# Routing of an eight-expert block: choices in pieces, bf16 slot tables, earlier second routing, later expert loads

## What was changed

The choosing of the two best experts is cut into four pieces of four tiles each, run after tiles 6, 10, 14 and 18 (first sequence) and 22, 26, 30 and 31 (second sequence); a gate product that opens a new group of four waits for the read of the group before. The slot tables are made of bf16 one-hots and five bf16 columns of values (tile number, partition, and the weight split in three) in place of f32 ones and two f32 columns; `finish` puts them together. The second sequence's ranks, weights and places are made before item 0's result is weighed, its one-hots after the results of items 0 to 3, its tables after items 1 to 4 and its slots after item 4 (before: item 6). The biases of the experts, eight rows, are loaded ahead of expert 4's weights, and the weights of experts 6 and 7 wait until 30 of the 32 output tiles are multiplied. `place` has the same instructions with other semaphore values.

```diff
-TABLE_AT = {4: (0, 1), 5: (2, 3, 4, 5), 6: (6, 7)}
+CHOOSE_AT = {4 * p + 6 + (NT if n else 0): (n, p) for n in range(2) for p in range(4 - n)}
+
+TABLE_AT = {1: (0, 1), 2: (2, 3), 3: (4, 5), 4: (6, 7)}
...
-RT_D, RT_M, RT_WT, RT_POS, RT_E, RT_OH, RT = 4, 10, 31, 37, 42, 42, 77
+RT_E, RT_OH, RT = 40, 40, 94
+OH = 6
+NV5 = 5 * NJ
+CH = 10
...
-    ball8 = at("ball8", [64, HID], BF16, SC + 26624)
...
-    spare = place_at("spare", [128, HID], BF16)
+    ball8 = place_at("ball8", [64, HID], BF16)
     borow = place_at("borow", [64, HID], BF16)
...
+            self.C = [own(f"rC{i}_", [128, 4 * NEXP * NEXP]) for i in range(2)]
+            self.val = own("rval", [128, 2 * NT, 5], BF16)
+            self.iota = own("riota", [128, 128], BF16)
+            self.oh = [own(f"roh{i}_", [128, 4, 128], BF16) for i in range(2)]
+            self.rhs = [own(f"rrhs{i}_", [128, 4, 5, NJ], BF16) for i in range(2)]
+            self.oj = [own(f"roj{i}_", [128, 4, NJ], BF16) for i in range(2)]
-            self.oh = [b[:, 0:512].rearrange("p (a q) -> p a q", a=4) for b in self.B]
-            self.rhs = [b[:, 512:824].rearrange("p (a v j) -> p a v j", a=4, v=2) for b in self.B]
-            self.oj = [b[:, 824:980].rearrange("p (a j) -> p a j", a=4) for b in self.B]
...
+            if u and u % 4 == 0:
+                t.wait_ge(v_ch, 4 * CH * n + CH * (u // 4 - 1) + 1)
...
         def ranks(n):
-            t.wait_ge(v_rt, RT * n + RT_M)
+            t.wait_ge(v_ch, 4 * CH * (n + 1))
...
         def table(n, c):
-            t.wait_ge(v_rt, RT * n + RT_OH + 4 * (c + 1))
+            t.wait_ge(v_rt, RT * n + RT_OH + OH * (c + 1))
             r = RTS[n]
             for i in range(4):
-                m = t.matmul(psG[:, 384:384 + 2 * NJ], r.oh[c % 2][:, i, :],
+                m = t.matmul(psG[:, 128:128 + NV5], r.oh[c % 2][:, i, :],
                              r.rhs[c % 2][:, i, :, :].rearrange("p v j -> p (v j)"),
                              start=(c == 0 and i == 0), stop=(c == 7 and i == 3))
             m.then_inc(t_tb, 1)
...
         turn3(0)
+        ranks(1)
         for i in range(NI):
             if i + 1 < NI and i + 1 != LEAD:
                 turn3(i + 1)
             ev2, nxt = expert(i, pieces)
             give_back(ev, pieces)
             ev, pieces = ev2, nxt
-            if i == 0:
-                ranks(1)
             for c in TABLE_AT.get(i, ()):
                 table(1, c)
             if i + 1 == LEAD:
...
-        def choose(n):
+        U84 = [128, 4, NEXP]
+        def choose(n, p):
+            b = 4 * CH * n + CH * p
+            r = RTS[n]
+            us = slice(4 * p, 4 * p + 4)
+            S, P, K, M, m = r.S[:, us, :], r.P[:, us, :], r.K[:, us, :], r.M[:, us, :], r.m[:, us]
+            A4, B4 = [q.rearrange("p (u e f) -> p u e f", u=4, e=NEXP) for q in r.C]
+            v.wait_ge(t_g, NT * n + 4 * p + 4)
+            if n == 0 and p == 0:
+                v.wait_ge(d_cst2, 4 * 16)
+            v.tensor_tensor(S, psL[n].rearrange("p (u e) -> p u e", u=NT)[:, us, :],
+                            bc(gbm[n], 1, U84), ALU.add).then_inc(v_ch, 1)
+            v.wait_ge(v_ch, b + 1)
+            v.tensor_scalar_max(S, S, GATE_EPS).then_inc(v_ch, 1)
+            v.wait_ge(v_ch, b + 2)
+            v.reduce_max(m, S, axis=AX.X).then_inc(v_ch, 1)
+            v.wait_ge(v_ch, b + 3)
+            v.tensor_tensor(P, S, bc(m, 2, U84), ALU.subtract).then_inc(v_ch, 1)
+            v.tensor_tensor(A4, bc(S, 2, U88), bc(S, 3, U88), ALU.is_gt).then_inc(v_ch, 1)
+            v.tensor_tensor(B4, bc(S, 2, U88), bc(S, 3, U88), ALU.is_ge).then_inc(v_ch, 1)
+            v.wait_ge(v_ch, b + 6)
+            v.tensor_tensor(r.C[1].rearrange("p (u g) -> p u g", u=4),
+                            r.C[1].rearrange("p (u g) -> p u g", u=4),
+                            bc(cc(C_TRI, 64), 1, [128, 4, 64]), ALU.mult).then_inc(v_ch, 1)
+            v.wait_ge(v_ch, b + 7)
+            v.tensor_tensor(r.C[0], r.C[0], r.C[1], ALU.max).then_inc(v_ch, 1)
+            v.wait_ge(v_ch, b + 8)
+            v.reduce_sum(K, A4, axis=AX.X).then_inc(v_ch, 1)
+            v.wait_ge(v_ch, b + 9)
+            v.tensor_scalar(M, K, 1.5, None, ALU.is_lt).then_inc(v_ch, 1)
...
+        def weigh(n):
...
-            v.wait_ge(t_g, NT * (n + 1))
             if n == 0:
-                v.wait_ge(d_cst2, 4 * 16)
                 v.wait_ge(t_v, V_HALF0)
             else:
                 v.wait_ge(t_o, NU)
-                v.wait_ge(v_rt, b)
+            v.wait_ge(v_ch, 4 * CH * (n + 1))
             v.wait_ge(s_gx, n + 1)
             v.reduce_sum(r.m, r.P, axis=AX.X).then_inc(v_rt, 1)
...
             v.reduce_sum(r.wk.rearrange("p (k u) -> p k u", k=2), r.Q2,
                          axis=AX.X).then_inc(v_rt, 1)
+            v.wait_ge(v_rt, b + 12)
+            v.tensor_copy(r.val[:, :, 2], r.wk).then_inc(v_rt, 1)
+            v.wait_ge(v_rt, b + 13)
+            v.tensor_tensor(r.slot, r.wk, r.val[:, :, 2], ALU.subtract).then_inc(v_rt, 1)
+            v.wait_ge(v_rt, b + 14)
+            v.tensor_copy(r.val[:, :, 3], r.slot).then_inc(v_rt, 1)
+            v.wait_ge(v_rt, b + 15)
+            v.tensor_tensor(r.val[:, :, 4], r.slot, r.val[:, :, 3], ALU.subtract).then_inc(v_rt, 1)
+            for k in range(2):
+                v.tensor_scalar_add(r.val[:, NT * k:NT * k + NT, 0], cc(C_J, NT),
+                                    1.0).then_inc(v_rt, 1)
+            v.tensor_copy(r.val[:, :, 1], cc(C_P, 1).to_broadcast([128, 2 * NT])).then_inc(v_rt, 1)
+            v.tensor_copy(r.iota, cc(C_IOTA, 128)).then_inc(v_rt, 1)
...
         def onehot(n, c):
-            b = RT * n + RT_OH + 4 * c
+            b = RT * n + RT_OH + OH * c
             r = RTS[n]
             AJ = [128, 4, NJ]
-            k, u = divmod(4 * c, NT)
+            A5 = [128, 4, 5, NJ]
             s = slice(4 * c, 4 * c + 4)
-            oj, rhs = r.oj[c % 2], r.rhs[c % 2]
             if c >= 2:
                 v.wait_ge(t_tb, 8 * n + c - 1)
             if c == 0:
                 v.wait_ge(v_rt, b)
-            v.tensor_tensor(oj, bc(r.j[:, s], 2, AJ), bc(cc(C_J128, NJ), 1, AJ),
+            v.tensor_tensor(r.oj[c % 2], bc(r.j[:, s], 2, AJ), bc(cc(C_J128, NJ), 1, AJ),
                             ALU.is_equal).then_inc(v_rt, 1)
+            for i in range(4):
+                v.tensor_scalar(r.oh[c % 2][:, i, :], r.iota, r.pos[:, 4 * c + i:4 * c + i + 1],
+                                None, ALU.is_equal).then_inc(v_rt, 1)
             v.wait_ge(v_rt, b + 1)
-            v.tensor_tensor(rhs[:, :, 0, :], oj, bc(cc(C_TOK + u, 4), 2, AJ),
+            v.tensor_tensor(r.rhs[c % 2], bc(r.oj[c % 2], 2, A5), bc(r.val[:, s, :], 3, A5),
                             ALU.mult).then_inc(v_rt, 1)
-            v.tensor_tensor(rhs[:, :, 1, :], oj, bc(r.wk[:, s], 2, AJ),
+
+        def finish(n):
+            b = RT * n + RT_OH + 8 * OH
+            r = RTS[n]
+            tab = [psG[:, 128 + NJ * k:128 + NJ * k + NJ] for k in range(5)]
+            v.wait_ge(t_tb, 8 * (n + 1))
+            v.tensor_scalar(r.E, tab[0], 0.0, cc(C_P, 1), ALU.is_equal,
                             ALU.mult).then_inc(v_rt, 1)
-            AQ = [128, 4, 128]
-            v.tensor_tensor(r.oh[c % 2], bc(r.pos[:, s], 2, AQ), bc(cc(C_IOTA, 128), 1, AQ),
-                            ALU.is_equal).then_inc(v_rt, 1)
-
-        def finish(n):
-            b = RT * n
-            r = RTS[n]
-            tab = psG[:, 384:384 + 2 * NJ]
-            v.wait_ge(t_tb, 8 * (n + 1))
-            v.tensor_scalar(r.E, tab[:, 0:NJ], 0.0, None, ALU.is_equal).then_inc(v_rt, 1)
-            v.wait_ge(v_rt, b + 75)
-            v.scalar_tensor_tensor(idx[n], r.E, cc(C_P, 1), tab[:, 0:NJ],
-                                   ALU.mult, ALU.add).then_inc(v_rt, 1)
-            v.tensor_copy(wsl[n], tab[:, NJ:2 * NJ]).then_inc(v_rt, 1)
+            v.wait_ge(v_rt, b + 1)
+            v.scalar_tensor_tensor(r.E, tab[0], 128.0, r.E, ALU.mult, ALU.add).then_inc(v_rt, 1)
+            v.tensor_copy(wsl[n], tab[2]).then_inc(v_rt, 1)
+            v.wait_ge(v_rt, b + 3)
+            v.tensor_tensor(idx[n], tab[1], r.E, ALU.add).then_inc(v_rt, 1)
+            v.tensor_tensor(wsl[n], wsl[n], tab[3], ALU.add).then_inc(v_rt, 1)
+            v.wait_ge(v_rt, b + 5)
+            v.tensor_tensor(wsl[n], wsl[n], tab[4], ALU.add).then_inc(v_rt, 1)
 
...
         for i in range(NU):
             out_tile(i)
-            if i == 18:
-                choose(0)
+            if i in CHOOSE_AT:
+                choose(*CHOOSE_AT[i])
             if i == 19:
                 weigh(0)
             if i == 20:
@@ -1199,20 +1224,18 @@
             if 21 <= i < 25:
                 onehot(0, 2 * (i - 21))
                 onehot(0, 2 * (i - 21) + 1)
-            if i == 26:
+            if i == 25:
                 finish(0)
         out_factors(NU - 1)
-        choose(1)
+        choose(1, 3)
+        weigh(1)
+        place(1)
         for i in range(NI):
```

(80 more changed lines are left out.)

41 lines of the change are left out of this document (10 added, 31 removed).

## What the kernel has to compute

```python
def _L0_ffn_ref(x, gate_W, gate_b, expert_W, expert_b):
    B, S, D, E, K = (4, 2048, 1024, 8, 2)
    EPS, W_THRES, TEMP = (0.0001, 0.1, 1.0)
    scores = jnp.maximum((x @ gate_W + gate_b) / TEMP, EPS)
    p = jax.nn.softmax(scores, axis=-1)
    _, topk_idx = jax.lax.top_k(p, K)
    topk_mask = jax.nn.one_hot(topk_idx, E, dtype=p.dtype).sum(-2) > 0
    w = jnp.maximum(p, W_THRES)
    w_gather = jnp.take_along_axis(w, topk_idx, axis=-1)
    total = jax.lax.stop_gradient(w_gather.sum(-1, keepdims=True))
    w = w / total
    comb = jnp.where(topk_mask, w, jnp.zeros_like(w))
    y = jnp.einsum('bsd,edf->bsef', x, expert_W) + expert_b
    return jnp.einsum('bsef,bse->bsf', y, comb) / K

# the layer; x is [16, 2048, 1024] float32, mod gives sa, ca, ga, sb, cb, gb per sequence
h = _layernorm(x, axis=-1) * (1 + ca) + sa
x = x + ga * _L0_attn_ref(h, Wq, Wk, Wv, Wo, bo)
h = _layernorm(x, axis=-1) * (1 + cb) + sb
x = x + gb * _L0_ffn_ref(h, gate_W, gate_b, expert_W, expert_b)
```

## Baseline

| what | value |
|---|---|
| measured time, median of 3 (lowest to highest) | 1039.19 us (1033.29 to 1040.56) |
| the profiled execution: its time, its span | 1029.57 us, 1028.0 us |
| span of the eight cores | 1019.6 to 1028.0 us |
| PE, DVE, ACT, POOL busy | 83%, 43%, 46%, 21% |
| from 590 to 630 us of the span: PE busy, DMA share | 8.62 and 4.63 us in 20 us each, 1.04 |
| from 720 to 800 us: PE busy, DMA share | 40.00 and 40.00 us in 40 us each, 0.92 and 0.94 |
| second routing: weights begin, last instruction of the places | 642.61 us, 655.09 us |
| eight table products of a pair in the first routing, f32 | 1.99 us |
| one turn of an item's multiplications (items 1 and 2) | 641.65 us, 645.98 us |

### Profiler output for the unedited kernel

One profiled execution on the slowest core, in us unless ns is written; L12 is line 12 of the kernel. 1 busy time (PEld: TensorE's weight loads), 2 busy tenths in 40 slices (PEclk: granted clock), 3 DMA queues, 4 the chain that ended last, 5 costly groups with the idle time before them and its releaser, 6 DMA issues.

```text
span 1028.0 us, 16775 instructions; the slowest of 8 cores (1019.6 to 1028.0 us)
## 1 busy us (share of the span) xinstructions
PE 855.8 (83%) x5264; PEld 418.9 (41%) x5264; DVE 442.4 (43%) x763; ACT 475.3 (46%) x1022; POOL 220.6 (21%) x183
## 2 busy tenths in 40 slices
PE   2644579898999988999689934969999999899984
PEld 0112244455544433444345412444444444444432
DVE  1458957851231543443686423732222222222221
ACT  3112234442326634556455433525666665566652
POOL 0100000000000000000000400236655655565553
PEclk9666789998999998999889975979999999999998
DMA  8995373369667498667754899459988989898988
GB/s 254 210 222 152 115 145 110 103 111 148 112 88 124 77 160 252 204 205 175 199 167 157 238 230 164 77 102 165 183 162 160 196 155 189 143 184 165 183 162 122
DMA packets 58777, 166.27 MB, mean 162 GB/s; under 512 B 7668, under 2 KB 7684, under 8 KB 58696
## 3 DMA queue, kind: packets, MB, share of 16 engines
q0 software_dynamic: 35616, 95.14, 55.5%
q1 hardware_dynamic: 23080, 70.06, 21.2%
HBM read 131.32 MB, written 67.64 MB: 194 GB/s over the span
## 4 chain that ended last, share of the span: by engine, by line
PE 43%; DMA 34%; issue 9%; DVE 8%; ACT 4%; SPq 2%; POOL 1%; DVEq 0%; POOLq 0%; ACTq 0%
DMA out<-ysb,idx 22%; PE psC L540 6%; DMA ball<-ball 5%; PE psA L717 4%; PE psC L602 4%; PE psB L620 4%; PE psB L717 3%; PE psA L602 3%; PE psB L602 2%; PE psA L620 2%; DMA xo<-x 2%; DMA WM<-wmod 2%; PE psA L473 2%; DMA xb<-x 2%; DVE lnst L872 2%
## 5 line engine op out<-in xcount | busy, mean ns | idle before, releaser
L1401 POOL DMA_INDIRECT out<-ysb,idx x78 | 124.9, 1602 | 206.3 <-DMA out<-ysb,idx 111.4
L717 PE MATMUL psA<-EXP,hgT 128*128 x624 | 150.4, 397 | 11.5 <-DMA ball<-ball 9.4
L1366 ACT ACTIVATE hgT<-psC,shift,scale 128x128 bf16<-128x128 bf16 x312 | 113.0, 468 | 83.9 <-PE psC L697 78.5
L1366 ACT ACTIVATE hgT<-psT,shift,scale 128x128 bf16<-128x128 bf16 x312 | 113.0, 469 | 78.2 <-PE psT L697 78.2
L717 PE MATMUL psB<-EXP,hgT 128*128 x624 | 144.4, 385 | 1.8 <-ACT hgT L1366 1.7
L1156 DVE SCALAR_TENSOR_TENSOR ysb<-psA,wsl,gb 128x1024 f32<-128x1024 f32 x39 | 50.1, 1284 | 131.2 <-PE psA L723 109.7
L1387 POOL DMA_INDIRECT hg<-h2scr,idx x78 | 76.8, 984 | 132.0 <-issue 131.4
L1156 DVE SCALAR_TENSOR_TENSOR ysb<-psB,wsl,gb 128x1024 f32<-128x1024 f32 x39 | 50.0, 1283 | 126.1 <-PE psB L723 116.2
L717 PEld LDWEIGHTS psA<-EXP,hgT 128*128 128x128 bf16 x624 | 61.9, 101 | 83.5 <-issue 24.2
L717 PEld LDWEIGHTS psB<-EXP,hgT 128*128 128x128 bf16 x624 | 60.3, 99 | 69.3 <-issue 6.7
L1287 ACT ACTIVATE SCR<-psC 64x256 bf16<-64x256 f32 (+1 forms) x88 | 41.7, 474 | 53.7 <-PE psC L602 52.9
(11 more groups left out here) (225 smaller groups left out, 1205.1 us busy)
## 6 DMA issues: line engine op xcount, KB each, us to landing
xb<-x SPq DMA_DIRECT2D x32, 512.0 KB, 3.5
xo<-x SPq DMA_DIRECT2D x32, 512.0 KB, 4.6
EXP<-expw POOLq DMA_DIRECT2D x8, 2048.0 KB, 32.1
out<-xo SPq DMA_DIRECT2D x32, 512.0 KB, 5.0
WM<-wmod SPq DMA_DIRECT2D x16, 512.0 KB, 19.0
h2scr<-h2b SPq DMA_DIRECT2D x32, 256.0 KB, 4.8
WMB<-wmod POOLq DMA_DIRECT2D x2, 2048.0 KB, 21.9
WM<-wmod POOLq DMA_DIRECT2D x2, 2048.0 KB, 24.1
```

Source lines behind the costliest of these rows:

```text
L717: t.matmul(halves(y)[h], hgT[i % 3][:, k, :], pieces[w][0], start=(k == 0), stop=False)
L1366: m = s.activation(hgT[i % 3][:, k, :], psH[i % 2][:, 128 * k:128 * k + 128], AF.Identity, bias=shift[:, k, n:n + 1], scale=scale[:, k, n: ...
L1401: g.indirect_dma_start(dout[n], bass.IndirectOffsetOnAxis(idx[n][:, j:j + 1], 0), ysb[i % NYS], None, compute_op=ALU.add).then_inc(d_y[n], 16)
```

## Forecast, written ahead of the run

Bounds: the way from the last gate product to the second sequence's first item, then chains of adds. 12 us behind that product plus 10 us from its coming earlier make 22 us, from 1039 to 1017 us, range 1006 to 1031.

## Measured

Change in run time: -0.93%.

| | before | after |
|---|---|---|
| measured time, median of 14 runs (lowest to highest) | 1039.29 us (1032.11 to 1115.31) | 1026.09 us (1022.85 to 1034.16) |
| ratio to the kernel before, 95% interval | | 0.9907 (0.988 to 0.9934) |
| the profiled execution: its time | 1029.57 us | 1026.44 us |
| first gather issued, median of 8 cores | 569.6 us | 561.8 us |
| last gate product ends | 616.7 us | 619.3 us |

The ratio says 0.93%, or 9.7 us of 1039, less than half of the 22 us that were forecast.

What follows compares the result with a forecast made beforehand.

Steps and rivals of the forecast that it cites:

- 12 of them behind the last gate product: From last gate product to item 7: item 7 starts some 58 us behind instead of 70, 12 us less.
- 10 from an earlier last gate product: Up to the last gate product: shorter choosing and tables, less some taken back, bring it 10 us earlier.
- 5 us less choosing at tile 18: At tile 18, before the last gate product: choosing takes some 5 us less.
- 1.2 us less in each of four pairs of tables: Before the last gate product: each of four pairs of tables takes 1.2 us less.
- the pieces at tiles 22 to 30 and the crowded DMA: Before the last gate product: these take back some of the gain from choosing and tables; no separate size given.
- choosing 4 us: Behind the last gate product: the last choice, in quarters, takes about 4 us, where choosing took 8.3.
- item 0 at 6 us: With the exponential and the shift of the rows, item 0 starts about 6 us behind the last gate product, against 13.6.
- first add at 20: Weights and places now precede the first result; adds begin about 20 us behind the last gate product, against 23.
- slots at 43: One-hots follow results 0 to 3 at about 5 us a pair; slots come about 43 us behind, against 61.
- gather of item 7 at 50: In GpSimd's program it stands behind item 4's add; four adds take 29.6 us, so issue is some 50 us behind.
- 337 us from item 7 to the end: From item 7 on the old pace holds, 337 us, so an earlier item 7 moves the end by nearly as much.
- The strongest other way: Experts 6 and 7 fill the queue, first adds crawl, waits at items 1 to 4 add up: 1046 us; no separate chance.

Runs made afterwards that it cites:

- another kernel with the same work up to there: Changed kernel with only the order of the second routing put back; times 1019.88 to 1056.68 us, too wide apart to tell the ratio.

## Afterwards

### Why the prediction missed: the right direction, and less than half the size

**What was measured.** The change made the kernel 0.93% faster, ratio 0.9907 (0.988 to 0.9934), 9.7 us; the forecast was 22 us, 12 of them behind the last gate product and 10 from an earlier last gate product. The measured 1026.09 us lay inside the range of 1006 to 1031 us; the size was wrong.

**The main cause of the gain: item 0 no longer waits for the biases.** The first item of the expert stage began 13.8 us behind the last gate product before and 6.8 after, and item 7, the second sequence's first, 69.2 and 60.6 us behind it. Before, the biases landed 11.0 to 17.8 us behind the last gate product, and item 0 waited for them in all eight cores; after the change they are there some 140 us ahead of it. The shorter choosing (8.35 us before, 3.6 after) was not what item 0 waited for: when choosing had ended, VectorE stood idle for 9.4 to 16.4 us until item 0's product came. With pieces and bf16 tables kept, but the order of the second routing and the places of the loads put back, item 7 began 61.9 to 64.4 us behind the last gate product in the four cores where the biases came in time, and 66.1 and 69.1 in the two where item 0 waited for them until 11.2 and 13.9. The median of those four is 62.8, so some 6.4 of the 8.6 us belong to the biases. No run moved the biases alone.

**The rest is the new order, and it needs the shorter choosing.** Weights and places now fill the time in which VectorE stood idle, and with that choosing comes onto the path. With its four pieces run in a row, choosing behind the last gate product took 14.2 us instead of 3.6, item 7 began 10.5 us later, tile 18 to 25 took 7.4 us more, and the kernel took 1.0118 times the time before (1.0002 to 1.0235) instead of 0.9907. The four pieces are 5.8 us dearer than the one run of the kernel before, so this run shows that choosing is on the path of the new order, and not what a kernel with the one run would take; from the 4.75 us by which 8.35 exceeds 3.6, an estimate is that item 7 would begin at 65.4, later than with the old order.

**The step that failed: the last gate product does not come 10 us earlier.** It came at 619.3 us instead of 616.7 in the median core, and at 614.9 in the three cores of another kernel with the same work up to there, so the 2.6 us may be scatter; the missing 10 are not. The forecast added 5 us less choosing at tile 18 and 1.2 us less in each of four pairs of tables. These make 9.8 us, so what it named against them, the pieces at tiles 22 to 30 and the crowded DMA, was counted at nothing. Choosing did get shorter (the distance from tile 18 to 19 fell from 11.5 to 7.0 us), and so did the tables' products (eight in 0.86 us instead of 1.99). Two things took it:

- Up to tile 25 only 2.5 us were left (58.2 instead of 60.7 from tile 18). Tile 23 to 25 won 1.2 us at each of two tiles. Tile 19 to 20 grew from 7.6 to 9.6 us, as the weights are now split in three there, which the forecast had counted for the second sequence alone. The distance from tile 22 to 23, where a piece of choosing joined the one-hots and statistics on VectorE, grew from 8.6 to 10.4 us.
- From tile 25 to the last gate product the shared DMA engines set the pace, and the time went from 61.2 to 64.4 us. The loads of the weights of experts 5, 6 and 7 run beside the last tiles: in one core the DMA share is 1.04 to 1.05 from 580 to 620 us, and a load of x (14.20 us) and a store (13.70 us) make up more than half of the chain from 572 to 622 us. With these three loads cut to an eighth, and the pieces of choosing left in place, the stretch took 51.3 us and tile 0 to the end 15.8 us less. With the loads whole and the pieces out of the stretch it took 62.6, so the pieces there cost no more than some 2 us of it. The load of expert 5 stands right behind the first gathers in GpSimd's queue, so an earlier first routing brings this traffic forward too: it was issued at 570.4 us instead of 578.1.

The crowded DMA had to be counted as the limit of the stretch. The profile before showed it: 8.62 and 4.63 us of PE work in 20 us each from 590 to 630, at a DMA share of 1.04.

**Behind the last gate product the sum was nearly right.** It had named the wait for the biases (13.6 us behind) and what would stand in its place. Forecast and median core: choosing 4 us, 3.6; item 0 at 6 us, 6.8; first add at 20, 19.0; slots at 43, 41; gather of item 7 at 50, 50.5; item 7 at 58, 60.6. The gather did stand behind the add of item 4: the indices came 18.2 us earlier and the gather only 9.7. The term was 12 us and measured 8.6, mostly because item 7 began 10.1 us after its gather was issued (7.9 before).

**The new order and the new loads were worth less than they seemed.** With the order of the second routing put back alone, item 7 began 62.4 us behind the last gate product, with the loads alone 61.0, with both 63.9, against 60.6. So they bring 3.3 us together at item 7 and none that could be seen at the end (651.3 us from tile 0 to the end with both put back, 652.9 with the change). The order trades the first add for the slots: the first add is at 14.9 us with the old order and 19.0 with the new. With the old order the gather of item 7 waits for the indices, with the new one for the add of item 4. Putting the loads back alone did not bring the wait for the biases back in four of six cores, so that run does not price the wait.

**An earlier item 7 did move the end, not by all of it.** The forecast had 337 us from item 7 to the end; it was 336.1 before and 339.8 after. The runs range from 333.8 to 339.8 and no cause was isolated, so the 3.7 us stay open.

**The strongest other way did not come.** Slow first adds behind the loads of experts 6 and 7 were to end at 1046 us. From the first to the fifth add it took 29.6 us in the median core before and after (31.3 in the slowest core after). Loads put off until behind the last gate product show the mechanism, though: the same four adds took 36.3 us, and the gather of item 7 came 57.2 us behind the last gate product instead of 50.5.

### What to carry to other kernels

Before adding up gains in a stretch, look whether PE idles there while the DMA share is near one: here only fewer bytes, or bytes moved at another time, changed its length, and work that finished earlier upstream started a competing load earlier. Before counting a shorter step, look what its engine waits for behind it: a step that ends in a wait gives nothing until the order of work puts something else into the wait. Cutting a serial step into pieces can cost more in sum (here 14.2 us for 8.35) and still pay, if the step is on the path and only the last piece follows the last input. When indices or data are made earlier, follow the program order of the queue that consumes them, since an issue behind a chain of waiting stores gives only part of it.

### What the runs showed of the hardware

The time of short VectorE operations fell by less than their size, which made the pieces dear: an operation on 32 elements per partition took 0.19 us and one on 128 took 0.29, and 256 against 1024 elements took 0.42 against 1.22 us. The bf16 one-hots' product with 195 columns took 0.25 us a piece, and eight of them 0.86 us against 1.99 for the f32 ones with 78 columns. Three loads of 2 MB each at the destination lengthened the stretch of the last seven tiles by 13 us, from 51.3 us in the median of the four cores that were counted to 64.4. Small transfers waited behind large ones: two loads of biases of 8 KB each, issued behind two loads of 2 MB in GpSimd's queue, landed 38.0 to 49.2 us after they were issued in the kernel before, and some 4 to 6 us after in the changed kernel, which issues them ahead of expert 4's weights.
